# Score products placed one by one among the value matmuls of a differential-attention block

## The diff under test

TensorE does one score product behind every second value matmul, from the fifth to the fifteenth token block of each pair of chunks, and no block of scores behind a chunk. In ScalarE's order the split of the weights of the next chunk (`w_hi`) stands behind the eighth M tile of a round, after the four evictions, and not at its start. The ring's order has the two W tiles at the same place, and the spills and loads that the SP queue does between ring loads are moved to match; the number of tiles, products and transfers is the same.

```diff
     for c in range(8):
-        for j in range(2):
-            ring_order.append(("W", 34 + 2 * c + j))
         for j in range(10):
             ring_order.append(("M", nm))
             nm += 1
+            if j == 7:
+                ring_order.append(("W", 34 + 2 * c))
+                ring_order.append(("W", 35 + 2 * c))
...
-                if c == 0 and j == 10:
+                if c == 0 and j == 7:
                     for d in range(3):
                         q.wait_ge(qks_done[d], 16 * (11 if d < 2 else 10))
                     q.wait_ge(mvsum_done, 3)
                     qk_load(0)
-                if c in (2, 4, 6) and j == 6:
+                if c in (2, 4, 6) and j == 2:
                     q.wait_ge(score_done, 2 * (c // 2))
                     qk_load(c // 2)
-                if c >= 1 and j in (5, 7, 9, 11):
-                    v_spill(4 * (c - 1) + (j - 5) // 2)
+                if c >= 1 and j in (3, 5, 7, 9):
+                    v_spill(4 * (c - 1) + (j - 3) // 2)
...
         for c in range(8):
-            w_hi(34 + 2 * c)
-            w_hi(35 + 2 * c)
             for j in range(10):
...
                 mean(m)
                 m += 1
+                if j == 7:
+                    w_hi(34 + 2 * c)
+                    w_hi(35 + 2 * c)
...
             for tb in range(8):
                 b = 4 * c + tb // 2
+                pair, step = (8 * c + tb) // 16, (8 * c + tb) % 16
...
                         k += 1
-                if tb % 2 == 1:
-                    mm.then_inc(v_done, 1)
+                        if k == 48 and tb % 2 == 1:
+                            mm.then_inc(v_done, 1)
+                        if k % 2 == 0 and 4 <= step <= 14:
+                            m = (step - 4) * 24 + k // 2 - 1
+                            if m < 256:
+                                score(pair, m)
+
+        def score(i, m):
+            hb, r = m // 128, m % 128
+            tt, par = 64 * hb + r // 2, r % 2
+            if m == 0:
+                for d in range(4):
+                    t.wait_ge(qk_ld[d], 16 * (i + 1))
+                if i >= 1:
+                    t.wait_ge(smsub_done, 4 * i)
+                else:
+                    t.wait_ge(mv_ready, 3)
...
+            mm = t.matmul(bank[32 * t4:32 * t4 + 32, (g % 16) * 32:(g % 16) * 32 + 32],
+                          st, mv, start=True, stop=True, tile_position=(64 * par, 32 * t4))
+            if r == 127:
                 mm.then_inc(score_done, 1)
 
         for c in range(8):
             v_chunk(c)
-            if c % 2 == 0:
-                scores(c // 2)
```

More of the change, by code:

```diff
@@ L308, in at_sp @@
             q.dma_start(out=ring(n), in_=ring_src(kind, i)).then_inc(ring_ld[n % NRING], 16)
-            vstart = pos[("W", 34)]
+            vstart = pos[("M", 112)]
             wstart = pos[("W", 50)]
@@ L318, in at_sp @@
                     qk_spill(30)
-                if c == 0 and j == 6:
+                if c == 0 and j == 3:
                     qk_spill(31)
-                if c == 0 and j == 10:
+                if c == 0 and j == 7:
                     for d in range(3):
@@ L574, in v_chunk @@
                         k += 1
-                if tb % 2 == 1:
-                    mm.then_inc(v_done, 1)
[L578 to L597, removed]
+                        if k == 48 and tb % 2 == 1:
[14 more added lines that the diff above has]
+                    t.wait_ge(mv_ready, 3)
+            t4, g = (tt % 8) // 2, 2 * (tt // 8) + tt % 2
+            bank = pbk[4 + 2 * par + hb]
+            st = Q2[64 * par:64 * par + 64, :].rearrange("p (i t) -> p i t", t=128)[:, :, tt]
+            mv = K2[64 * par:64 * par + 64, :].rearrange("p (i t) -> p i t", t=128)[:, :, tt]
+            mm = t.matmul(bank[32 * t4:32 * t4 + 32, (g % 16) * 32:(g % 16) * 32 + 32],
+                          st, mv, start=True, stop=True, tile_position=(64 * par, 32 * t4))
+            if r == 127:
                 mm.then_inc(score_done, 1)
```

## What the kernel has to compute

```python
mod = (silu(c) @ wmod).reshape(1, 6, 1, 2048)          # sa, ca, ga, sb, cb, gb
h = layernorm(x) * (1 + ca) + sa
q = split_qk(h @ Wq.T) * SCALE                          # 32 half-heads of 64
k = split_qk(h @ Wk.T)
v = (h @ Wv.T).reshape(b, n, 16, 128).transpose(0, 2, 1, 3)
att = softmax(einsum('bnqd,bnkd->bnqk', q, k))          # within a token: 32 x 32
diff = att[:, :, :16, :16] - lam * att[:, :, 16:, 16:]  # (parts that are read)
out = rmsnorm(einsum('bnah,bhnd->bnad', diff, v)) * (1 - LAM_INIT)
x = x + ga * (out.reshape(b, n, 2048) @ Wo.T + bo)
h = layernorm(x) * (1 + cb) + sb
x = x + gb * ffn(h)      # ternary weights, 8-bit activations, a Hadamard transform before w_down
```

## Where the time went without the edit

| | |
|---|---|
| time, median of 3 | 3718.83 us (3702.36 to 3721.14) |
| the profiled execution: its time, its span | 3753.36 us, 3751.5 us |
| TensorE matmuls busy | 3092.8 us, 82% |
| VectorE, ScalarE busy | 1774.1 us, 47%; 1259.1 us, 34% |
| DMA | 825.46 MB, 220 GB/s |
| value matmuls (L569), 3,072 | 373.1 us busy, 35.0 idle before them |

### One profiled run, no edit

How to read it: one execution, slowest core, us unless ns; L and a number is a source line. 1 busy time by engine, 2 the same in 40 slices (tenths; PEclk the granted TensorE clock), 3 DMA queues, 4 the chain that set the end, 5 groups by cost and what they waited for, 6 DMA issues and landing times. The chain is left out here.

```text
span 3751.5 us, 47426 instructions; the slowest of 8 cores (3673.8 to 3751.5 us)
## 1 busy us (share of the span) xinstructions
PE 3092.8 (82%) x18938; PEld 1797.7 (48%) x18938; DVE 1774.1 (47%) x1648; ACT 1259.1 (34%) x1402; POOL 0.2 (0%) x4
## 2 busy tenths in 40 slices
PE   6179999999778786999912999899999990489899
PEld 2134444446667676444411444344344440378788
DVE  4840012221121227555567466566556546876751
ACT  2054453434353446211113444444453440111100
POOL 0000000000000000000000000000000000000000
PEclk9578999999889778999955999999999995699999
DMA  9567888887998683666532666967977846465754
GB/s 305 202 213 227 269 276 283 274 286 237 258 273 230 209 250 103 228 224 224 191 134 72 221 212 213 270 219 216 275 220 228 253 154 229 135 204 199 248 180 158
DMA packets 217705, 825.46 MB, mean 220 GB/s; under 512 B 14608, under 2 KB 104720, under 8 KB 139664
## 3 DMA queue, kind: packets, MB, share of 16 engines
q1 hardware_dynamic: 209040, 788.87, 65.7%
q10 hardware_dynamic: 8448, 33.56, 3.0%
HBM read 730.09 MB, written 92.27 MB: 219 GB/s over the span
## 5 line engine op out<-in xcount | busy, mean ns | idle before, releaser
L538 PE MATMUL PS<-AR 128*128 128x512 bf16 x4608 | 1037.8, 390 | 26.1 <-DVE AR L758 12.4
L1243 PE MATMUL PS<-AR 128*128 128x512 bf16 x4096 | 917.2, 383 | 17.8 <-DVE AR L1376 17.8
L538 PEld LDWEIGHTS PS<-AR 128*128 128x128 bf16 x4608 | 459.8, 100 | 602.9 <-issue 139.1
L1243 PEld LDWEIGHTS PS<-AR 128*128 128x128 bf16 x4096 | 404.0, 99 | 555.0 <-issue 109.0
L749 DVE TENSOR_TENSOR AR<-AR 128x2048 bf16<-128x2048 f32 x64 | 150.0, 2353 | 778.3 <-ACT AR L386 778.3
L1296 PE MATMUL PS<-AR 128*128 128x256 bf16 x4096 | 464.3, 278 | 48.6 <-DMA AR<-tD 31.1
L1296 PEld LDWEIGHTS PS<-AR 128*128 128x128 fp8e4 x4096 | 407.5, 100 | 104.3 <-issue 50.8
L391 ACT ACTIVATE AR<-AR 128x2048 f32<-128x2048 f32 x192 | 372.7, 1943 | 179.1 <-DMA AR<-wdP 127.5
L569 PE MATMUL PS<-AR 128*128 128x256 bf16 x3072 | 373.1, 289 | 35.0 <-ACT AR L410 25.4
L1155 ACT ACTIVATE AR<-AR,ppt 128x2048 int16<-128x2048 f32 x192 | 376.1, 1987 | 35.1 <-DMA AR<-wgP 34.2
L569 PEld LDWEIGHTS PS<-AR 128*128 128x128 bf16 x3072 | 317.7, 104 | 89.5 <-issue 37.0
(11 more groups left out here) (137 smaller groups left out, 1858.4 us busy)
## 6 DMA issues: line engine op xcount, KB each, us to landing
AR<-wgP SPq DMA_DIRECT2D x128, 1024.0 KB, 7.4
AR<-wuP SPq DMA_DIRECT2D x128, 1024.0 KB, 8.9
AR<-wdP SPq DMA_DIRECT2D x128, 1024.0 KB, 11.0
AR<-wmP SPq DMA_DIRECT2D x96, 1024.0 KB, 9.3
AR<-wP SPq DMA_DIRECT2D x64, 1024.0 KB, 9.9
AR<-tD SPq DMA_DIRECT2D x64, 1024.0 KB, 6.7
uscr<-AR SPq DMA_DIRECT2D x64, 512.0 KB, 11.8
AR<-uscr ACTq DMA_DIRECT2D x16, 2048.0 KB, 23.5
```

The source lines that it names most:

```text
L538: mm = t.matmul(bank, wt[:, ci * 128:(ci + 1) * 128], mv[:, ci * 1024 + half * 512:ci * 1024 + half * 512 + 512], start=(k == 0), stop=(k ...
L1243: mm = t.matmul(bank[:, :], w[:, ci * 128:(ci + 1) * 128], H2Q[:, ci * 1024 + h * 512:ci * 1024 + h * 512 + 512], start=(ci == 0), stop=(c ...
```

## Measured

Change in run time: +10.0%.

The kernel became slower: 1.1003 times the time of before, 95% interval 1.0949 to 1.1056. It took 4079.68, 4084.89 and 4125.28 us. Some executions of every kernel here run longer, at a lower granted clock on one die or both; the times in this document are of the others, but the one that the profile of the changed kernel recorded (4372.89 us) is of that kind, so I read it on core 4 and in the value stage only. On that core a projection matmul took 381 ns on the mean, against 382 in the trace of before.

A forecast was written before the change was run, and what follows sets the result against it. TensorE was taken to set the end in the value stage. In us, -101 - 25 - 15 + 72 + 9 + 15 + 5 + 12 = -28, with some 9 more for issue gaps -37: 3682 us, range 3635 to 3740.

The forecast's parts named there:

- what is left of a score is its own passes: Value stage on TensorE: 0.04 us of passes plus any unhidden value weight load, 0.07 us a score, 72 us for 1,024.
- The way to slower that I named: Value stage: a lone score hides neither its own load nor the next, 0.16 us, 92 us more, about 3774 us; slower 0.19.
- the low clock at the score blocks: Value stage: the block at clock 0.54 goes, and with it perhaps 15 us of the slow chunk behind it.
- Score instructions among value matmuls no longer wait for issue: Value stage: the scores' 53.4 us of issue idle should vanish, their instructions being fetched while value matmuls run.
- the 25.4 us that I took for that wait: Value stage: TensorE's wait for ScalarE's eviction behind the next chunk's weight split, 25.4 us, taken away.
- The two small terms against the change: First loads of queries and keys needed half a chunk earlier, 15 us more; last softmax starting later, about 5 us of tail.
- The term for the transfers: Value stage: transfers, already at 322 GB/s in a block, have a shorter stage to fit into, 12 us given back.

## Afterwards

### Why the prediction was wrong

I forecast 3682 us, 37 us faster than the 3718.83 of before; the kernel took 1.1003 times as long as before, some 370 us more.

**The main cause: 1,024 changes of the tile's size.** A lone 64 x 32 score behind every two whole-array value matmuls added 0.365 us at full clock (two value matmuls and a score take 0.583 us, two value matmuls alone 0.218), 374 us for the 1,024. With scores of the same tiles in bf16 it added 0.30; with f32 products on the whole array at the same places 0.155, their weight loads again starting 0.1 us ahead of the matmul, and the kernel took 3753.84 us beside 3724.67. With the scores in groups of 24 behind a token block a score cost 0.055 us and the kernel took 0.9842 of the time of before. What costs is the change between the whole array and the small tiles: neither the score's load nor the next value load overlaps the work ahead of it. The Trainium skill says in "TensorEngine Tiling (Array Packing)", section "Key Properties", that changing the tiling mode, and not just the tile, drains TensorE. These traces agree: a score's load starts only 0.32 us behind the first of its two value matmuls, whose moves take 0.218, and the way there and back with one bf16 pass costs about 0.3 us.

**The step that failed: "what is left of a score is its own passes".** I took 0.04 us of busy time from the dense blocks and added 0.03 for a load not quite hidden, 72 us in all. The term was 1,024 x 0.365 = 374 us. The 0.04 came from a row in which all neighbours had the same tile size, so it held no change at all. The way to slower that I named had the right mechanism, a lone score that hides neither load, but priced it at 0.16 us, without a row for that figure, and so at 3774 us.

**The second part: the clock.** I expected the low clock at the score blocks to go, and with it perhaps 15 us. It became worse: on core 4 the first and the last pair of chunks ran at 0.50, the 1.2 GHz level, where two value matmuls and a score took 0.8125 us in place of 0.583. About 505 scores lie in those stretches (998 score records at two each, and a few at the edges), so 505 x 0.2295 = 116 us were lost there, nearly all of it by the value matmuls. Ahead of the first stretch TensorE had waited 15.4 us for keys from HBM, and in 901 to 915 us it was busy 3.12 of 14 us at 0.68; it came back to 1.00 after the pair, when plain value matmuls ran. With groups of 24 the first group stood behind a like wait (11.6 us on core 0), but the next 48 value matmuls already brought 1.00 back: they took 7.04 us, the 48 after them 5.41. Whole-array products at the same places held 1.00 as well. So a whole pair at the low level was seen only where single small tiles stand among whole-array matmuls, though not in every such pair.

**The sum of core 4** nearly closes: 374 for the scores less the 94 of before (39.2 busy, 54.6 issue), 5 more for the first load, 26 less for the eviction, 9 less for issue ahead of value matmuls, 116 for the clock, and 22 less for the low clock of before (3,072 value matmuls were 357.3 us busy then, 335 at 0.109 each) give 344 us; the value stage, from its first matmul to the start of its last, grew from 498 to 849 us, 351. Seven stay open.

**What was right.** Score instructions among value matmuls no longer wait for issue: 54.6 us became 0.3. The eviction ahead of the weight split removed its wait, 28.4 us to 2.5 on that core. The new order alone, with the scores still in blocks of 256, brought 0.9884 (0.9849 to 0.9919), about 43 us, more than the 25.4 us that I took for that wait, since the first load of keys did not stop TensorE either (10.6 us before, none then) and the value matmuls were 10.6 us less busy. The two small terms against the change had the right sign: the first load's wait grew from 10.6 to 15.4 us where I had added 15, and the wait ahead of the attention's first value product from 9.8 to 12.6 where I had added 5. The term for the transfers never came into play here, since the stage became longer. In the kernel with groups of 24 it may have: on core 4 the DMA share was 0.98 at 285 GB/s from 900 to 1310 us, and TensorE waited 17.7 us for the eviction; no run shows that the one caused the other.

**What stays open.** On core 4 the two middle pairs of chunks ran the same pattern at 1.00, and no run tells why one pair keeps the level and another does not. The first pair, behind the wait for keys, fell on all eight cores. Ahead of the third pair TensorE of core 4 was idle for 1.8 us of 1320 to 1340 and stayed at 1.00; ahead of the fourth it was idle for 1.1 us of 1500 to 1520 and fell, so the longer gap was not the worse one. No run parts the change of size from the idle time that it brings. Nor was it tried which of the tile's two sizes, rows or columns, brings the wait.

### What to carry to other kernels

Interleave small-tile matmuls with whole-array ones in groups, not singly: 24 at a time cost 0.055 us each where singles cost 0.365, and were as free of issue waits. Over blocks of 256 in the same order they gained only about 12 us, which the intervals do not clear. A price read from a dense block holds only among neighbours of the same tile size; before spreading work out, look in the trace for a place where the two forms already alternate, or measure one. And separate the parts of a change: here the new order alone was worth 1.2%, hidden under a loss ten times as large.

### What the runs showed of the hardware that was not expected

- The price of a change of tile size is nearly the same at both levels of the clock: 0.365 us at 1.00 and 0.388 at 0.50 for f32 scores (0.30 in bf16 at 1.00).
- A change between bf16 and f32 on the whole array costs no such wait: loads started 0.10 to 0.11 us ahead of their matmuls across it.
- TensorE can show as busy without a gap and still be granted the 1.2 GHz level: 40.00 of 40 us busy at 0.50 in the stretch of lone scores, where the busy time of a matmul holds the wait for the one ahead of it.
